# A graph layer and a slice attention: paired edge chunks, weight work in another order, a rebuilt attention and output loop

### Which function is being tuned?

```python
edge_index = jnp.stack([src, dst])
x = x + _L0_gnn_ref(_layernorm(x), edge_index, W, b)
x = x + _L0_ffn_ref(_layernorm(x)[None], ...)[0]

# _L0_gnn_ref
neigh_sum = segment_sum(input_matrix[src], dst, num_segments=N_NODES)
deg = segment_sum(ones_like(dst), dst, num_segments=N_NODES)
neigh_mean = neigh_sum / maximum(deg, 1.0)[:, None]
out = relu(concatenate([input_matrix, neigh_mean], -1) @ W + b)
return out / maximum(norm(out, axis=-1, keepdims=True), EPS)

# _L0_ffn_ref
slice_weights = softmax((x_mid @ W_slice + b_slice) / temp, axis=-1)
slice_norm = slice_weights.sum(axis=2)
slice_token = einsum('bhnc,bhng->bhgc', fx_mid, slice_weights) / (slice_norm[..., None] + 1e-05)
q, k, v = slice_token @ W_q, slice_token @ W_k, slice_token @ W_v
attn = softmax(einsum('bhgc,bhkc->bhgk', q, k) * SCALE, axis=-1)
out_slice = einsum('bhgk,bhkc->bhgc', attn, v)
out_x = einsum('bhgc,bhng->bhnc', out_slice, slice_weights)
return out_x.transpose(0, 2, 1, 3).reshape(B, N, INNER) @ W_out + b_out
```

### Which lines change?

In the edge stage GpSimd's step runs for odd chunks only and issues two gathers, one power of two chunks and two scatters; the bound of the scatter is put into a register once; lags grow by one or two steps, the rings of index and product columns from four to eight. Targets and next targets come in one load with rows of 129, the bias row is broadcast once and copied three times, the weights of the attention are loaded in the middle of the fills, and the matmuls that form the combined weights stand ahead of the edge loop on TensorE, with their VectorE part ahead of the loop too. In the attention the reciprocal of the slice norms is taken in columns and spread by matmuls, copies are shared with ScalarE, the head outputs of two heads lie on 128 partitions, and the first low part stands ahead of the output matrix. The output loop multiplies the high part of the weights by the low and high halves of the matrix in one matmul of 512 columns, and VectorE adds the two halves in two instructions.

```diff
-                def edge_rows(tile, source, shift, done):
-
-                    whole = (CHUNKS - 1) * P
-                    sp.dma_start(tile[0:CHUNKS - 1, :],
-                                 source[shift:whole + shift].rearrange("(c i) -> c i", i=P)).then_inc(done, 16)
-                    sp.dma_start(tile[CHUNKS - 1:CHUNKS, 0:TAIL_EDGES - shift],
-                                 source[whole + shift:EDGES].rearrange("(c i) -> c i", c=1)).then_inc(done, 16)
-
-                sp.wait_ge(filled, 3)
-                edge_rows(dst_r, dst, 0, edges_in)
-                edge_rows(nxt_r, dst, 1, edges_in)
-                edge_rows(src_r, src, 0, edges_in)
-                sp.dma_start(wx[:, :, :], W_x.rearrange("(k p) n -> p k n", p=P)).then_inc(big, 16)
+                whole = (CHUNKS - 1) * P
+                sp.wait_ge(filled, 2)
+                sp.dma_start(src_r[0:CHUNKS - 1, :], src[0:whole].rearrange("(c i) -> c i", i=P)).then_inc(edges_in, 16)
+                sp.dma_start(dst_r[0:CHUNKS - 1, :], with_next(dst, CHUNKS - 1)).then_inc(edges_in, 16)
+                sp.dma_start(src_r[CHUNKS - 1:CHUNKS, 0:TAIL_EDGES],
+                             src[whole:EDGES].rearrange("(c i) -> c i", c=1)).then_inc(edges_in, 16)
                 sp.dma_start(w1[:, :, :], gW[0:D].rearrange("(k p) n -> p k n", p=P)).then_inc(big, 16)
                 sp.dma_start(W2[:, :, :], gW[D:2 * D].rearrange("(k p) n -> p k n", p=P)).then_inc(big, 16)
 
-
-                sp.wait_ge(fill_in, TILES * 16)
+                def late_weights():
...
+                run_steps(sp, GROUPS, 2, 2, 5, fill_step, {9: late_weights})
+                sp.wait_ge(late, 8 * 16)
+                for i in range(8):
+                    sp.wait_ge(scattered_rows[i], 16 * len(range(i, CHUNKS, 8)))
...
-                for t in range(TILES):
-                    act.dma_start(fill[:, t, :], gb.partition_broadcast(P)).then_inc(fill_in, 16)
+                act.wait_ge(filled, 2)
+                act.dma_start(dst_r[CHUNKS - 1:CHUNKS, 0:TAIL_EDGES],
+                              dst[(CHUNKS - 1) * P:EDGES].rearrange("(c i) -> c i", c=1)).then_inc(edges_in, 16)
+                act.dma_start(wx[:, :, :], W_x.rearrange("(k p) n -> p k n", p=P)).then_inc(big, 16)
+                act.dma_start(fill[:, 0, :], gb.partition_broadcast(P)).then_inc(fill_in, 16)
...
+                last_node = pool.to_reg(NODES - 1)
+
+                def gather(j):
+                    pool.indirect_dma_start(xg[:, j % 8, :], None, x,
+                                            bass.IndirectOffsetOnAxis(ap=g_idx[:, j % 8:j % 8 + 1], axis=0)
+                                            ).then_inc(gathered[j % 8], 16)
+
+                def scatter(j):
+                    pool.indirect_dma_start(nbr, bass.IndirectOffsetOnAxis(ap=s_idx[:, j % 8:j % 8 + 1], axis=0),
+                                            product[:, j % 8, :], None, bounds_check=last_node,
+                                            oob_is_err=False).then_inc(scattered_rows[j % 8], 16)
+
                 def step(turn, j):
+                    if j % 2 == 0:
+                        return
                     n = turn * U + j
                     if inside(n, CHUNKS):
-                        at_least(pool, xe_ready, n - 7)
                         pool.wait_ge(indexed, n + 1)
                         gate(pool)
-                        pool.indirect_dma_start(xg[:, j, :], None, x,
-                                                bass.IndirectOffsetOnAxis(ap=g_idx[:, j:j + 1], axis=0)
-                                                ).then_inc(gathered[j], 16)
-                    n = turn * U + j - 3
-                    if j % 2 and inside(n, CHUNKS):
-                        r = (j - 3) % 8
+                        gather(j - 1)
+                        gather(j)
+                    n = turn * U + j - POW_LAG - 1
+                    if inside(n, CHUNKS):
+                        r = (j - POW_LAG - 1) % 8
                         pool.wait_ge(e_eps, n + 2)
                         pool.tensor_tensor(e_rstd[:, r:r + 2], e_var[:, r:r + 2], minus_half[:, 0:2],
                                            ALU.pow).then_inc(e_pow, 1)
-                    n = turn * U + j - 9
-                    if inside(n, CHUNKS):
-                        r = (j - 9) % 4
+                    n = turn * U + j - SCATTER_LAG
+                    if inside(n, CHUNKS):
                         pool.wait_ge(product_ready, n + 1)
                         gate(pool)
-                        pool.indirect_dma_start(nbr, bass.IndirectOffsetOnAxis(ap=s_idx[:, r:r + 1], axis=0),
-                                                product[:, r, :], None, bounds_check=NODES - 1,
-                                                oob_is_err=False).then_inc(scattered_rows[r], 16)
-
-                run_steps(pool, CHUNKS, 9, U, 2, step)
+                        scatter(j - SCATTER_LAG - 1)
+                        scatter(j - SCATTER_LAG)
+
+                run_steps(pool, CHUNKS, LAG_A, U, 2, step)
...
+                then(v.tensor_copy(src_i[:, :], bank[6][:, 0:CHUNKS]))
+                v.tensor_copy(g_idx[:, :], src_i[:, 0:8]).then_inc(indexed, 8)
...
                 def edge_step(turn, j):
                     n = turn * U + j
                     if inside(n, CHUNKS):
-                        at_least(v, gathered[j], turn * 16)
-                        gate(v)
-                        v.tensor_copy(key[:, j, :], keys[:, bass.ds(n, 1), :].rearrange("p a b -> p (a b)"))
-                        v.tensor_copy(g_idx[:, j:j + 1], src_i[:, bass.ds(n, 1)]).then_inc(indexed, 1)
-                    n = turn * U + j - 2
-                    if inside(n, CHUNKS):
-                        r = (j - 2) % 8
-                        v.wait_ge(gathered[r], (turn + (j - 2) // 8) * 16 + 16)
+                        if not isinstance(n, int) or n >= 8:
+                            at_least(v, gathered[j], turn * 16)
+                            gate(v)
+                            v.tensor_copy(g_idx[:, j:j + 1], src_i[:, bass.ds(n, 1)]).then_inc(indexed, 1)
+                        v.tensor_copy(key[:, j, :], keys[:, bass.ds(n, 1), :].rearrange("p a b -> p (a b)")).then_inc(keyed, 1)
...
+                part_centre()
+                run_steps(v, CHUNKS, LAG_A, U, 2, edge_step, {2: part_targets, 4: part_bias, 6: part_scale,
+                                                              10: part_high, 12: part_low, 15: part_fx})
...
+                pe.wait_ge(columns_read, 1)
+                for k in range(KC):
+                    pe.matmul(bank[6][:, 0:D], ones_f[:, :], w1[:, k, :], start=(k == 0), stop=(k == KC - 1))
                 pe.wait_ge(wx_copied, 4)
-                pe.wait_ge(ones_set, 2)
+                pe.wait_ge(small, 5 * 16)
+                pe.wait_ge(wx_centred, 1)
+                for h in range(HEADS):
+                    cols = slice(h * SLICES, (h + 1) * SLICES)
+                    pe.matmul(bank[4][:, cols], wxC[:, h, 0:P], ws[:, :], start=True, stop=True)
+                    pe.matmul(bank[5][:, cols], wxC[:, h, P + 1:D + 1], ws[:, :], start=True, stop=False)
+                    last = pe.matmul(bank[5][:, cols], hot[0:1, :], bs[0:1, :], start=False, stop=True)
+                last.then_inc(c_done, 1)
...
+                pe.wait_ge(by_vector, V["zt1"])
+                for c in range(HC):
+                    last = pe.matmul(bank[0][:, c:c + 1], zt[:, 1, c * P:(c + 1) * P], last_row[:, :],
+                                     start=True, stop=True)
+                last.then_inc(by_tensor, 1)
+                pe.wait_ge(by_scalar, S["zt0"])
+                for h in range(HEADS // 2):
+                    tokens(h)
+                pe.wait_ge(by_vector, V["norm_r"])
+                for c in range(HC):
+                    last = pe.matmul(bank[2][0:HD, c * P:(c + 1) * P], norm_r[:, c:c + 1].to_broadcast([P, HD]),
+                                     ident[:, :], start=True, stop=True)
+                last.then_inc(by_tensor, 1)
+                for h in range(HEADS // 2, HEADS):
+                    last = tokens(h)
+                last.then_inc(by_tensor, 1)
+                pe.wait_ge(by_vector, V["tokT"])
...
-                    last = pe.matmul(bank[1][0:HD, hs(h)], val[:, hs(h)], attT[:, hs(h)], start=True, stop=True)
-                last.then_inc(tp, 1)
-                pe.wait_ge(tv, 14)
-
-                for h in range(HEADS):
-                    last = pe.matmul(bank[2 + h // 2][:, (h % 2) * D:(h % 2 + 1) * D],
-                                     oT[:, (h // 2) * P:(h // 2 + 1) * P], wo[:, h, :], start=True, stop=True)
-                last.then_inc(tp, 1)
+                    last = pe.matmul(bank[2][:, hs(h)], val[:, h // 2, h % 2].rearrange("p a d -> p (a d)"),
+                                     attT[:, hs(h)], start=True, stop=True)
+                last.then_inc(by_tensor, 1)
```

(98 more changed lines are left out.)

315 lines of the change are left out of this document (150 added, 165 removed).

### What did one profiled run look like?

How to read it: one execution, slowest core, us unless ns; L and a number is a source line. 1 busy time by engine, 2 the same in 40 slices (tenths; PEclk the granted TensorE clock), 3 DMA queues, 4 the chain that set the end, 5 groups by cost and what they waited for, 6 DMA issues and landing times. The chain is left out here.

```text
span 2705.9 us, 58289 instructions
## 1 busy us (share of the span) xinstructions
PE 2569.5 (95%) x16355; PEld 2267.3 (84%) x16355; DVE 2200.6 (81%) x4679; ACT 1871.1 (69%) x3632; POOL 1912.4 (71%) x1652
## 2 busy tenths in 40 slices
PE   4888859999999999999999999999999799999999
PEld 3666648888888888888888888888887599999999
DVE  3666659999999999999999999999997466666665
ACT  1455558888888888889888988898887133333332
POOL 2887849999999999999999999999999000000000
PEclk9999989999999999999999999999999699999999
DMA  6994233344344434443443344344432499999996
GB/s 227 342 350 154 85 120 144 146 155 155 143 152 155 151 144 147 155 152 143 155 155 145 144 153 155 145 149 155 154 139 93 187 366 374 377 365 375 373 372 257
DMA packets 152837, 541.61 MB, mean 200 GB/s; under 512 B 18579, under 2 KB 20544, under 8 KB 152788
## 3 DMA queue, kind: packets, MB, share of 16 engines
q1 hardware_dynamic: 140576, 514.70, 50.5%
q0 software_dynamic: 9408, 24.25, 2.9%
q10 hardware_dynamic: 2804, 2.07, 0.3%
HBM read 272.84 MB, written 269.57 MB: 200 GB/s over the span
## 5 line engine op out<-in xcount | busy, mean ns | idle before, releaser
L872 POOL TENSOR_TENSOR wL<-w,wH 128x1024 fp32r<-128x1024 f32 x196 | 471.7, 2407 | 2.8 <-ACT wH L1010 2.7
L1307 ACT ACTIVATE wTH<-wTg 128x2048 fp32r<-128x2048 f32 x98 | 187.8, 1918 | 379.1 <-PE banks L1229 379.1
L1227 PE MATMUL banks<-ML,wTH 128*128 128x256 f32 x1568 | 439.8, 280 | 7.9 <-DVE wTL L1284 7.9
L1228 PE MATMUL banks<-MH,wTL 128*128 128x256 f32 x1568 | 439.5, 280 | 0.0
L1229 PE MATMUL banks<-MH,wTH 128*128 128x256 f32 x1568 | 439.5, 280 | 0.0
L887 POOL TENSOR_TENSOR w<-e,erec 128x1024 f32<-128x1024 f32 x196 | 374.9, 1913 | 0.4 <-DVE erec L967 0.4
L1060 PE MATMUL banks<-CL,yTH 128*128 128x512 f32 x784 | 325.1, 415 | 4.1 <-DVE yTL L972 4.0
L1078 PE MATMUL banks<-wL,yH 128*128 128x512 f32 (+1 forms) x784 | 327.6, 418 | 1.4 <-POOL wL L872 1.4
L1284 DVE TENSOR_TENSOR wTL<-wTg,wTH 128x2048 fp32r<-128x2048 f32 x98 | 224.5, 2292 | 121.6 <-ACT wTH L1307 121.6
L1080 PE MATMUL banks<-wH,yL 128*128 128x512 f32 (+1 forms) x784 | 313.1, 399 | 0.0
L1082 PE MATMUL banks<-wH,yH 128*128 128x512 f32 (+1 forms) x784 | 310.7, 396 | 0.0
(11 more groups left out here) (201 smaller groups left out, 7223.7 us busy)
## 6 DMA issues: line engine op xcount, KB each, us to landing
wT_s<-wT SPq DMA_DIRECT2D x196, 512.0 KB, 3.3
wTg<-wT_s SPq DMA_DIRECT2D x98, 1024.0 KB, 7.2
nbr<-fill SPq DMA_DIRECT2D x98, 512.0 KB
ns<-nbr SPq DMA_DIRECT2D x98, 512.0 KB, 4.9
x_s<-x SPq DMA_DIRECT2D x98, 512.0 KB, 2.7
x1g<-x_s SPq DMA_DIRECT2D x98, 512.0 KB, 8.8
xs<-in_x SPq DMA_DIRECT2D x97, 512.0 KB, 4.0
out_x<-res SPq DMA_DIRECT2D x97, 512.0 KB, 5.7
```

The lines of the kernel that those rows point to most:

```text
L872: pool.tensor_tensor(wL[:, r2, :], w[:, r2, :], wH[:, r2, :].bitcast(F32), ALU.subtract).then_inc(wL_ready, 1)
L1227: pe.matmul(to, wTH[:, r, at], ML[:, k, :], start=(k == 0), stop=False)
L1228: pe.matmul(to, wTL[:, r, at], MH[:, k, :], start=False, stop=False)
```

### How fast was the old version?

| what | before |
|---|---|
| time of the kernel, median of 3 runs | 2708.41 us |
| the profiled execution's own time | 2707.89 us |
| its span | 2705.9 us |
| TensorE busy | 2569.5 us (95%) |
| VectorE busy | 2200.6 us (81%) |
| ScalarE busy | 1871.1 us (69%) |
| GpSimd busy | 1912.4 us (71%) |

### What happened to the run time?

Faster: a run takes 1.4% less time than it did.

The changed kernel takes 2674.82 us (median of four runs, 2670.49 to 2675.43) against 2710.43 us (median of four, 2707.51 to 2714.91) for the kernel before: 35.6 us less. The ratio of the means is 0.9864, with an interval of 0.9845 to 0.9882, so the gain of 1.4% is clear of the noise. The profiled execution of after took 2675.1 us with a span of 2673.3 us, 32.6 us less than the span of before.

| stage, from the profiled executions (us) | before | after | difference |
|---|---|---|---|
| start to the moment when VectorE takes up the edge lists | 22.75 | 11.35 | -11.40 |
| from there to the first load of the pair loop | 332.93 | 326.31 | -6.62 |
| pair loop (unchanged) | 1751.83 | 1751.48 | -0.35 |
| attention | 39.78 | 28.61 | -11.17 |
| output loop | 558.61 | 555.55 | -3.06 |

A forecast was written before the change was run, and what follows sets the result against it. GpSimd was to pace the edge stage, the attention to be serial, and TensorE to be 100% busy in the output loop. Savings of 12 + 10 + 12 + 3 = 37 us gave 2671 us, range 2650 to 2692.

The forecast's parts named there:

- Pairing the chunks on GpSimd: Edge stage: pairing takes waits and gates out of every second transfer, 0.12 us of gap in each of 98 chunks, 12 us.
- The start of the edge stage: Ahead of the steady state: eighth gather, at 63.34 us after 12.36 us of waiting, comes forward by 10 us.
- the matmuls of the combined weights ahead of the loop: Edge stage start: the eighth gather's index waits behind these matmuls; moving them is one of three reasons for 10 us.
- The attention: Serial stretch behind the pair loop: fewer matmuls and additions, overlap, shared copies and a shorter reciprocal save 12 us.
- half the matmuls, two additions and the low part under them: Attention, output weights: half as many matmuls save 3.6 us, two additions about 2, first low part under the matmuls 2.3.
- The copies shared with ScalarE and the reciprocal of columns: Attention: copies shared with ScalarE and the shorter reciprocal save some 4 us.
- The output loop: Last stretch: wider matmuls gain nothing, TensorE being 100% busy with the same columns to move; 3 us counted all the same.
- The other side: Output loop: four dependent additions at 1.05 us make VectorE need 6.4 us a group, losing 78 us, about 2749; slower given 0.05.
- the 4.9 from the durations: Output loop: VectorE's 3.56 us of a 5.62 us group plus two more additions of 0.68 makes 4.9, which still fits.

### Why was the prediction near the time, and where its sum was wrong?

**The main cause.** The kernel is 32.6 us shorter in the profiled executions chiefly because the edge lists arrive 11.4 us earlier (22.75 to 11.35 us) and because the attention, a chain in which every step waits for the one before, is 11.2 us shorter (39.78 to 28.61 us). The new loads alone, put into the old kernel, took it from 2709.58 to 2694.82 us; put back to the old loads, the changed kernel went from 2674.82 to 2691.23, with the lists at 27.77 us, even later than in the old kernel. The rebuilt attention and output loop alone took the old kernel from 2710.11 to 2692.96. The rest is 6.6 us from the edge loop behind the lists and 3.1 from the output loop.

**Pairing the chunks on GpSimd, forecast at 12 us: this step failed.** The argument was that a wait and a gate fall away before every second transfer and take 0.12 us of gap with them in each of 98 chunks. They were never in the gap. Between two indirect transfers GpSimd leaves 0.30 us, and after a power 0.18 to 0.19, with or without a wait and a gate; two chunks take 5.87 us before, after, and with pairing alone undone, and that last kernel took 2671.77 us, no longer than the full change. The trace of before already spoke for this: of the 23.8 us of idle time ahead of its scatters 22.0 were put down to "issue", in which GpSimd waits for nothing that the profile shows, and not to another engine. The Trainium skill, on its page "DMA: Bandwidth & Descriptors", section "SWDGE vs HWDGE vs iDMA", says that software on a core of GpSimd computes the descriptors of the DMAs that GpSimd issues. The trace agrees with a cost that comes with every transfer, about 1.0 us and 0.30 behind it, though no run here shows what the 0.30 us is made of.

**The start of the edge stage, forecast at 10 us: mis-sized, and one of its three reasons was wrong.** The reasons were indices for eight gathers at once, shorter edge loads, and the matmuls of the combined weights ahead of the loop; the third was the wrong one. The edge stage became 20.9 us shorter in the kernel with pairing undone (first load of the pair loop at 334.74 us instead of 355.68) and 18.0 in the full change. The forecast measured the start by the eighth gather and laid its wait of 12.36 us to those matmuls. Two other things weighed more. The lists were 11.4 us late, which shows in the row of VectorE's first cast, idle from the start and released by a DMA; that delay passes through the stage one for one, for with the old loads put back into the changed kernel the lists came 16.42 us later and the pair loop began 16.17 us later. And from the lists to the pair loop the kernel without pairing needs 323.63 us where before needs 332.93, 9.3 us less. Of that the order of the matmuls is about a microsecond: with them back in the loop the eighth gather still began at 28.34 us and the kernel took 2675.7. They begin 21.5 us behind the lists in before, 11.4 in the full change and 12.9 with them back in the new loop, and take 12 to 13 us of TensorE each time, so it is the new loop and not their place in it that brings them forward. Some 8 us are left, by difference, to the indices of eight gathers written at once, the larger rings and the lags, the steps by which the parts of a chunk's work trail one another; that they do it was not measured alone. What of the loads brings the lists forward (their order, their number, the single bias broadcast or the late weights) was not taken apart either. The Trainium skill, on the same page, section "Issuing engines are not separate DMA queues", says that DMAs started by different engines run on the same 16 DMA engines and interleave. The lists' arrival fits that, 27.77 us with the old loads on both queues and 11.35 with few ahead of them, without proving which transfer was in the way. Most of it is issue: SyncE's issue of the last list load ended at 16.94 us there and at 4.82 here, which is 12.1 of the 16.4 us.

**The attention, forecast at 12 us: 11.2 measured, more than 1 of it the clock's and not the change's.** Its parts moved as follows. From the first output-weight matmul to the output loop, half the matmuls, two additions and the low part under them saved 9.3 us, forecast as 3.6, 2 and 2.3. The copies shared with ScalarE and the reciprocal of columns were to save 4, and 3.4 went there, but not for these reasons alone. From the tokens to the maximum of the scores it is 3.8 us less. The copies explain 2.3 of it, for which TensorE waited for VectorE ahead of the scores in the old kernel and no longer does. Most of the rest is clock: the matmuls of the scores, of the same form in both, took 1.97 us at a granted clock of 0.50 and now 1.11 at 1.00, those of the values 1.57 us around a clock of 0.76 and now 1.09 at 1.00. The reciprocal saved nothing. The 3.35 us of the wide reciprocal went, and two sets of matmuls of 1.87 and 1.91 us took its place, so the tokens are ready 8.73 us behind the stage's start instead of 8.33, both mostly at a granted clock of 0.50; in the kernel with pairing undone, which has the same attention and began it at 1.00, they are ready after 5.50. One term was missing: the matmuls of the head outputs give 128 rows now and take 3.69 us up to the copy behind them where they took 2.07, 1.6 us lost. 9.3 + 3.4 - 1.6 is the 11.1 us of the difference, within rounding. In the five kernels that have the new attention it takes 25.36 to 28.61 us, in the two with the old one 39.31 and 39.78, so the gain lies between about 11 and 14 us.

**The output loop, forecast at 3 us: 3.1 measured, for no reason that the forecast gave.** It said that the wider matmuls gain nothing and counted 3 us without saying from what. TensorE is busy throughout in both forms, and a group costs 5.575 us instead of 5.614; what shortens it no run here shows. The other side, that four dependent additions of VectorE would take 1.05 us each with their waits and so 6.4 us a group, did not come: VectorE is busy 4.94 us a group, as the 4.9 from the durations said, and each addition takes 0.68 or 0.69 us.

So the forecast of 2671 us lay 3.8 below the measured time by luck, through two errors that cancel: 12 us for a gain by pairing that did not exist, and 10 for a start that was worth 18 in the full change and about 21 without pairing.

### What carries over to other kernels?

Do not count idle time as the price of a wait where the profile puts it down to "issue" and not to another engine; a run without the wait shows whether it has a price. Read the first instruction of each engine too: one whose idle time reaches back to the start and ends on a DMA shows time that the first loads hold, and in a chain that is paced from there to its end it comes back whole. When two terms of a sum act on the same stage, predict a mark for each, not only their total, or one error can hide the other. And before a shorter serial stretch is put down to a change, compare the granted clock in both.

### What did the runs show of the hardware?

GpSimd's indirect transfers keep a fixed pace: 0.97 to 1.05 us each and 0.30 us between them in the steady state, with or without a wait between, before and after the change.

A list load of a single row can hold its queue for long at the start of the program: SyncE spent 4.02 and 4.88 us issuing two of them in before, 2.69 on the last in after, and 7.92 on the last with the old loads put back; another one took 0.56 us in before. What it waits for there, the rows do not show.

The same attention code ran at two clocks. These two windows are of after, the last 6 us ahead of the attention and its first 6 (stretch and its length, then busy time and instructions of TensorE, its weight loads, VectorE, ScalarE and GpSimd, then the granted clock, the share of the DMA engines and GB/s):

```profile
2083.00:2089.00 6.00, 4.58 (x19) 2.96 (x17) 0.00 (x0) 0.61 (x2) 2.04 (x1) 0.87 0.21 87
...
2089.00:2095.00 6.00, 5.09 (x32) 5.08 (x33) 1.03 (x3) 0.60 (x1) 0.56 (x2) 0.50 0.72 279
```

and these of the kernel with pairing undone:

```profile
2083.00:2088.00 5.00, 3.46 (x17) 2.38 (x14) 0.00 (x0) 0.60 (x1) 1.56 (x2) 1.00 0.26 105
...
2088.00:2094.00 6.00, 4.37 (x49) 3.97 (x50) 1.72 (x4) 1.19 (x2) 0.55 (x2) 1.00 0.79 294
```

In the first the granted clock is 0.50, the level of 1.2 GHz, and 32 matmuls end in 6 us; in the second it is 1.00, 2.4 GHz, and 49 do. The attention takes 28.61 us there and 25.36 here. The 0.87 ahead of the first is a mean: up to 2087 us the clock was 1.00, from 2087.5 us 0.50. In the last 6 us before that fall TensorE was busy 4.61 us, and in the last 6 us ahead of the attention in the other kernel 4.46, not less where the clock then fell; what decided it is open. Over the whole attention the granted clock is 0.54 before the change, 0.67 in after and 0.71 with pairing undone. A difference of 3 us between two such kernels can be this alone, which is why the cost of pairing is read at the start of the pair loop and not at the end.

In the profiled execution of the old kernel with the new loads alone, the output loop, whose code is that of before, took 565.26 us instead of 558.61, at the same granted clock of 1.00: 845 matmuls in 100 us instead of 855. Nothing in its rows explains this.
